# A decoder layer on one core: the setup in another order, and tile gates copied out of their buffer two tiles ahead

### What does this kernel compute?

```
x = x + self_attention(layernorm(x))       # 8 heads of 64, partial rope, compressed + selected + window branch, gated
x = x + cross_attention(layernorm(x), ctx) # 16 heads of 8, keys from 64 context rows and x itself
x = x + experts(layernorm(x))              # 8 experts, the best 2 for each row, 128 -> 512 -> 128
```

### Which lines change?

In the setup SP's list begins with the first tiles of `x`, and a bias load (`b1_raw`) stands ahead of the ten small loads. DVE's statistics and normalised rows of the first sequence stand ahead of its work on weights; the wait for the small loads stands behind the weight products; `kc` stands ahead of `clear_later`. POOL takes the inverse deviation before the block masks, and rope and norms before the window masks and `select`; the zeroing of `a_OT` and `a_LT` comes behind all of these, and counts in `consts_ready`, so that later waits for that semaphore have other numbers. In the experts DVE copies target rows and gates of a tile into eight small buffers in `dve_low`, two tiles ahead of their use, and SP's load waits only for `xlo_ready` of tile t-4.

```diff
-        self.idu = f("idu", [self.OBUF, 2], U32)
+        self.idu, self.gate = f("idu", [2 * self.OBUF, 2], U32), f("gate", [2 * self.OBUF, 2])
 def dve_low(self, dve, t):
+        g, xs = t % (2 * self.OBUF), self.xs[:, t % self.XBUF, :, :]
         dve.wait_ge(self.xhi_ready, t + 1)
+        dve.tensor_copy(self.idu[:, g, :], xs[:, :, 0])
+        dve.tensor_copy(self.gate[:, g, :], xs[:, :, 1])
 def dve_rows(self, dve, st, t, e):
-        dve.tensor_copy(self.idu[:, b, :], xs[:, :, 0])
-            last = dve.tensor_scalar(self.ost[:, b, s, :], o32[:, s, :], xs[:, s, 1:2], None, ALU.mult)
+            last = dve.tensor_scalar(self.ost[:, b, s, :], o32[:, s, :], gate[:, s:s + 1], None, ALU.mult)
 def sync(self, sp):                                   # of the experts
             if t >= self.XBUF:
-                sp.wait_ge(self.XT_ps, t - self.XBUF + 1)
-                sp.wait_ge(self.o_ready, t - self.XBUF + 1)
+                sp.wait_ge(self.xlo_ready, t - self.XBUF + 1)
 def vector(self, dve):                                # of the self-attention
-        for what in ("stats", "hn", "hTlo"):
+        for what in ("stats", "hn"):
             self.dve_early(dve, st, 0, what)
+        self.k.self_vector_first(dve)                 # wait for the weights, aKV_hi, aKV_lo, wqcT
+        self.dve_early(dve, st, 0, "hTlo")
+        self.k.self_vector_products(dve)              # WQ_hi, WQ_lo, Weff, b1
         self.clear_probs(dve)
+        self.k.self_vector_small(dve)                 # wait for the small loads
...
         self.dve_front(dve, None, 0, 0, "QSlo")
+        self.dve_front(dve, None, 0, 0, "kc")
         self.k.clear_later(dve)
-        for what in ("kc", "vc", "cg"):
+        for what in ("vc", "cg"):
 def gpsimd(self, pool):                               # of the self-attention
-        pool.memset(self.OT[:, :, :, :], 0.0)
-        pool.memset(self.LT[:, :], 0.0)
-        self.pool_rstd(pool, 0)
-        self.k.self_pool_windows(pool)
+        pool.wait_ge(self.k.self_small, 16 * self.k.SELF_SMALL)
         self.pool_rope(pool, 0)
         self.pool_query_norms(pool, 0)
         self.pool_key_norms(pool, 0)
+        self.k.self_pool_windows(pool)
         self.k.self_pool_select(pool)
+        pool.memset(self.OT[:, :, :, :], 0.0)
+        pool.memset(self.LT[:, :], 0.0).then_inc(self.k.consts_ready, 1)
 def sync_setup(self, sp):
+        sp.dma_start(self.x_all[:, t0:t0 + first, :], self.x_v[:, 0:first, :]).then_inc(self.x_loaded[0], 16)
         self.self_sync(sp)
-        sp.dma_start(self.x_all[:, t0:t0 + first, :], self.x_v[:, 0:first, :]).then_inc(self.x_loaded[0], 16)
-        self.self_sync_small(sp)
         sp.dma_start(self.b1_raw[:, :], ap["L0_ffn_b1"].rearrange("e (c p) -> (e c) p", p=P))\
             .then_inc(self.b1_loaded, 16)
+        self.self_sync_small(sp)
```

More of the change, by code:

```diff
@@ L434, in dve_rows @@
     def dve_rows(self, dve, st, t, e):
-        b, xs = t % self.OBUF, self.xs[:, t % self.XBUF, :, :]
+        b, gate = t % self.OBUF, self.gate[:, t % (2 * self.OBUF), :]
         if t >= self.OBUF:
             dve.wait_ge(self.sent[b], 32 * (t // self.OBUF))
-        dve.tensor_copy(self.idu[:, b, :], xs[:, :, 0])
         dve.wait_ge(self.o_ps, t + 1)
@@ L477, in gpsimd @@
             for s in range(2):
-                pool.indirect_dma_start(k.y_dram[:, :], bass.IndirectOffsetOnAxis(ap=self.idu[:, b, s:s + 1], axis=0),
+                pool.indirect_dma_start(k.y_dram[:, :], bass.IndirectOffsetOnAxis(ap=self.idu[:, t % (2 * self.OBUF), s:s + 1], axis=0),
                                         self.ost[:, b, s, :], None, bounds_check=2 * self.N - 1, oob_is_err=False)\
@@ L927, in tensor @@
             self.pe_front(pe, 0, 0, j)
-        pe.wait_ge(self.k.consts_ready, 5)
+        pe.wait_ge(self.k.consts_ready, 6)
         for h in range(self.AHEAD):
@@ L1800, in tensor @@
     def tensor(self, pe):
-        for what in ("hT", "q", "K"):
+        for what in ("q", "K"):
             self.pe_early(pe, 0, what, first=True)
+        pe.wait_ge(self.k.consts_ready, 2)
         for what in ("QT", "KT", "V", "cg", "vc"):
@@ L1892, in vector @@
         self.k.vector_later(dve)
+        dve.wait_ge(self.k.consts_ready, 2)
         self.dve_front(dve, rope, 0, 0, "rope")
@@ L1908, in vector @@
         dve.wait_ge(self.k.x_loaded[1], 16)
-        dve.wait_ge(self.k.consts_ready, 3)
+        dve.wait_ge(self.k.consts_ready, 5)
         dve.wait_ge(self.k.cleared, 3)
@@ L1959, in scalar @@
         self.act_tail(act, 0, 1, 0)
-        act.wait_ge(self.k.consts_ready, 3)
+        act.wait_ge(self.k.consts_ready, 5)
         act.wait_ge(self.k.cleared, 2)
@@ L2158, in self_tensor @@
         last.then_inc(self.self_T_ps, 1)
+        self.selfatt.pe_early(pe, 0, "hT", first=True)
         pe.wait_ge(self.self_T, 2)
@@ L2168, in self_scalar, with self_vector_first @@
         act.copy(self.wogT[:, :, :].rearrange("p c d -> p (c d)"), self.ps[0:64, 1, :]).then_inc(self.self_T, 1)
-    def self_vector(self, dve):
+    def self_vector_first(self, dve):
         ps, st = self.ps, self.self_dst
-        H, NB = SelfAttention.H, self.S // SelfAttention.CR
         dve.wait_ge(self.self_loaded, 16 * self.SELF_LOADS)
@@ L2179, in self_vector, with self_vector_small @@
         dve.tensor_copy(self.wqcT[:, :], ps[0:32, 2, 0:P]).then_inc(self.self_T, 1)
+    def self_vector_small(self, dve):
+        st, NB = self.self_dst, self.S // SelfAttention.CR
         dve.wait_ge(self.self_small, 16 * self.SELF_SMALL)
@@ L2350, in gpsimd_setup @@
                                    base=0, pattern=[[-1, P]], channel_multiplier=1))
-        pool.tensor_copy(self.ident16[:, :], self.identF[:, :])
-        pool.tensor_copy(self.identB[:, :], self.identF[:, :]).then_inc(self.consts_ready, 1)
         pool.memset(self.minus_half[:, :], -0.5)
@@ L2355, in gpsimd_setup @@
         pool.memset(self.one_row[:, :], 1.0)
+        pool.tensor_copy(self.ident16[:, :], self.identF[:, :])
+        pool.tensor_copy(self.identB[:, :], self.identF[:, :]).then_inc(self.consts_ready, 1)
+        self.selfatt.pool_rstd(pool, 0)
         self.self_pool_blocks(pool)
@@ L2401, in vector_setup @@
         dve.memset(self.pad_row[:, :, 1:], 0.0).then_inc(self.cleared, 1)
-        self.self_vector(dve)
-        dve.wait_ge(self.b1T_ready, 1)
-        dve.tensor_copy(self.b1_sb[:, :], self.ps[:, 7, 0:self.E * self.C]).then_inc(self.b1_ready, 1)
         dve.wait_ge(self.x_loaded[0], 16)
-        dve.wait_ge(self.consts_ready, 2)
+        dve.wait_ge(self.consts_ready, 1)
     def clear_later(self, dve):
@@ L2434, in tensor_setup @@
         pe.wait_ge(self.b1_ready, 1)
-        pe.wait_ge(self.consts_ready, 2)
     def tensor_later(self, pe):
@@ L2444, in scalar_setup @@
         self.self_scalar(act)
+        self.selfatt.act_early(act, 0, "hT")
         act.wait_ge(self.b1_ready, 1)
@@ L2472, in _ @@
             dve.wait_ge(self.cleared, 3)
-            dve.wait_ge(self.consts_ready, 6)
+            dve.wait_ge(self.consts_ready, 7)
             dve.wait_ge(self.small_loaded, 16 * self.SMALL)
@@ L2490, in _ @@
             self.tensor_later(pe)
-            pe.wait_ge(self.consts_ready, 6)
+            pe.wait_ge(self.consts_ready, 7)
             pe.wait_ge(self.ffn_split.sem, self.ffn_split.value(self.E, 0))
```

6 lines of the change are left out of this document (5 added, 1 removed).

### What does the profiler show before the change?

The page is one execution under the profiler, slowest core; times in us unless marked ns, Lnnn a source line. Parts: engine busy times, 40 slices in busy tenths (PEclk is TensorE's granted clock), DMA queues, the critical chain, the costliest instruction groups (busy, mean ns, idle before and its releaser), DMA issues.

```text
span 1340.2 us, 34698 instructions
## 1 busy us (share of the span) xinstructions
PE 1132.7 (85%) x13651; PEld 781.9 (58%) x13651; DVE 938.0 (70%) x3517; ACT 574.4 (43%) x1305; POOL 321.9 (24%) x422
## 2 busy tenths in 40 slices
PE   2599999999999999997788888888887887399892
PEld 1256666666666666665455555555554554288782
DVE  4588888888888888885477776777777767233334
ACT  1144444444444444441354444545444444155451
POOL 6222122112111111113000122030313113345552
PEclk9999999899999999997688888888888888599996
DMA  4000000000000007992000000000000000122225
GB/s 111 1 2 10 2 10 2 10 2 10 2 10 2 10 2 162 201 201 38 4 2 2 3 16 13 6 18 2 18 2 18 8 11 18 32 64 70 69 67 190
DMA packets 61248, 47.52 MB, mean 35 GB/s; under 512 B 6318, under 2 KB 55377, under 8 KB 60577
## 3 DMA queue, kind: packets, MB, share of 16 engines
q1 hardware_dynamic: 56496, 36.71, 13.0%
q0 software_dynamic: 4592, 8.60, 2.0%
HBM read 17.57 MB, written 28.64 MB: 34 GB/s over the span
## 4 chain that ended last, share of the span: by engine, by line
PE 64%; DVE 22%; DMA 5%; issue 3%; POOL 2%; ACT 2%; SPq 1%; POOLq 0%; DVEq 0%; ACTq 0%
PE ps L1656 5%; PE ps L1579 4%; DVE x_mneg L778 4%; PE ps L686 4%; PE ps L768 4%; DMA f_xs<-sorted_rows 3%; DVE x_mneg L777 3%; PE ps L1634 3%; PE ps L1632 3%; PE ps L849 3%; PE ps L380 3%; PE ps L1785 3%; PE ps L1629 2%; PE ps L1668 2%; PE ps L1637 2%
## 5 line engine op out<-in xcount | busy, mean ns | idle before, releaser
L838 ACT ACTIVATE x_E<-ps 128x512 f32<-128x512 f32 x256 | 152.4, 608 | 68.1 <-PE ps L818 66.3
L777 DVE TENSOR_REDUCE x_mneg<-ps 128x1 f32<-128x192 f32 x262 | 92.4, 353 | 100.8 <-PE ps L762 99.9
L768 PE MATMUL ps<-x_QM,x_KT 32*128 32x256 f16 (+2 forms) x771 | 108.0, 250 | 24.7 <-DVE x_QM L803 11.9
L778 DVE TENSOR_REDUCE x_mneg<-ps 128x1 f32<-128x320 f32 x262 | 125.9, 481 | 0.0
L768 PE MATMUL ps<-x_KT,x_QT 24*128 24x192 f16 (+1 forms) x524 | 110.9, 295 | 0.8 <-issue 0.8
L1555 POOL TENSOR_TENSOR a_rope<-a_qraw,rope_sb 128x144 f32<-128x144 f32 x36 | 18.1, 501 | 378.5 <-ACT a_sq L1511 378.5
L1645 ACT ACTIVATE a_E<-ps 128x512 f32<-128x512 f32 x128 | 77.2, 603 | 72.3 <-PE ps L1637 72.3
L1675 ACT COPY a_OT<-ps 128x448 f32<-128x448 f32 x65 | 34.6, 532 | 147.6 <-PE ps L1656 147.6
L478 POOL DMA_INDIRECT expert_rows<-f_ost,f_idu x78 | 76.9, 985 | 81.7 <-DVE f_ost L447 69.0
L768 PEld LDWEIGHTS ps<-x_QM,x_KT 32*128 32x128 f16 x771 | 55.1, 96 | 65.3 <-DVE x_QM L803 20.6
L1579 PE MATMUL ps<-a_KT,a_QT 128*64 128x128 f16 (+3 forms) x660 | 82.1, 233 | 0.0
(11 more groups left out here) (363 smaller groups left out, 2964.4 us busy)
## 6 DMA issues: line engine op xcount, KB each, us to landing
sorted_rows<-pad_row SPq DMA_DIRECT2D x8, 2080.0 KB, 28.7
f_xs<-sorted_rows SPq DMA_DIRECT2D x39, 130.0 KB, 2.2
f_y<-expert_rows SPq DMA_DIRECT2D x4, 1024.0 KB, 5.8
ffn_raw<-in_L_ffn_W_dram SPq DMA_DIRECT2D x8, 256.0 KB, 2.7
out_dram<-f_y SPq DMA_DIRECT2D x8, 256.0 KB, 5.4
expert_rows<-f_ost,f_idu POOLq DMA_INDIRECT x78
sorted_rows<-r_rows,r_posu POOLq DMA_INDIRECT x64, 2.3
ctx_all<-in_ctx_dram SPq DMA_DIRECT2D x1, 512.0 KB, 6.7
```

The costliest lines, as they stand in the source:

```text
L768: pe.matmul(out, weights, moving, start=start, stop=False, skip_group_check=True)
L777: dve.tensor_reduce(m[:, 0:1], S[:, 0:192], AX.X, ALU.max, negate=True)
L778: dve.tensor_reduce(m[:, 1:2], S[:, 192:512], AX.X, ALU.max, negate=True)\
L838: act.activation(self.E32[:, u % 2, h % 4, :], self.t_bank(h), ACT.Exp).then_inc(self.exp_done.sem, 1)
```

### How long did it take before?

| | |
|---|---|
| time, median of 3 runs | 1339.04 us |
| the profiled execution | 1341.94 us |
| its span, first to last instruction | 1340.2 us |
| PE busy in the span | 85% |
| DVE busy | 70% |
| ACT busy | 43% |
| POOL busy | 24% |

### What was expected?

It took late loads to hold PE in the experts and a chain of single steps to bound the setup; 12.9 us (experts) plus 6.2 us (setup) gave 19.1 us off 1339.04, forecast 1320.0 us, range 1313 to 1328.

### Faster or slower?

The edit saved 1.3% of the run time.

The changed kernel took 1323.91 us (median of 4 runs, 1320.98 to 1324.43) against 1339.60 us for the kernel before: ratio 0.9871, 95% interval [0.9842, 0.9901]. The forecast was 1320.0 us, range 1313 to 1328, faster. Direction and range were right; the time is 3.9 us above the forecast (a gain of 15.7 us where the sum gave 19.1), and in the first pair of profiles the two terms of the sum were wrong in opposite directions.

A forecast was written before the change was run, and what follows sets the result against it.

The forecast's parts named there:

- the two terms of the sum: Experts 12.9 us and setup 6.2 us faster, together 19.1 us.
- POOL not in the way: Experts: POOL needs 2.3 us a tile, under the pace; the rival, POOL setting the pace, 1326.7 us, had chance 0.09.
- the copies hidden behind the first tile: Experts: DVE's added copies delay `f_xlo` by up to 0.3 us, covered by 2.07 us except at the first tile.
- 3.37 us a tile: Experts: PE's pace once loads no longer hold it, instead of a mean of 3.775 us a tile.
- 14.2: Experts: upper bound of the gain in us, from the paces, 35 x (3.775 - 3.37); the waits gave 11.1.
- 13.2: Experts: gain in us taken between 11.1 and 14.2, nearer the paces; less 0.3 it gives 12.9.
- Setup up to `qn`: Setup: `q` near 14.6, rope at the context's landing at 28.25, `qn` at 30.16, 5.2 us earlier.
- `QSlo`: Setup: it loses 2.9 us beside POOL's `select`, possible 0 to 4.4, and ends at 37.2, 5.2 us earlier.
- POOL's zeroing of `a_OT`: Setup: 3.51 us on POOL beside DVE's zeroing costs between nothing and 3.5 us; taken as nothing.
- about 1: Setup: gain in us if the `a_OT` zeroing works against it, instead of 6.2.
- Only moved in time: Self-attention loop, cross-attention and routing keep their instructions and only move in time.
- The rival on the clock: Experts: TensorE without pauses is granted clock 0.8, a tile takes 4.21 us, total 1348.1 us; chance 0.05.

The follow-up runs named there:

- c2: The kernel before, unchanged, run once more for a second profile: 1343.26 us.
- e5: e3 with VectorE's late weight splitting and wait for the context moved from ahead of rope to behind `QSlo`: 1318.11 us against 1340.01 for the kernel before.
- e4: Changed kernel with the first sequence's `a_kcg` scaling as a two-input SCALAR_TENSOR_TENSOR instead of a TENSOR_SCALAR: 1322.78 us, ratio 0.9858 to the kernel before.
- e7: Changed kernel with two token buffers in the experts instead of four: 1322.36 us, ratio 0.9869 to the kernel before.
- e3: Changed kernel with POOL's zeroing of `a_OT` and `a_LT` moved ahead of its rope: 1320.48 us, ratio 0.9843 to the kernel before.
- e6: e5 with `clear_later` in three pieces at idle places and e4's two-input form of `a_kcg`: 1315.75 us against 1340.01 for the kernel before.
- c1: The changed kernel, unchanged, run again for a second profile: 1324.25 us against 1341.15 for the kernel before.
- e1: The kernel before with only the changed expert stage, its setup as it was: 1326.79 us against 1340.93 for the kernel before.
- e2: The changed kernel with the expert stage of before, so only the new setup: 1339.15 us against 1340.93 for the kernel before.

### Why was the prediction right or wrong?

**Experts, direction and mechanism right, the new pace misread.** Waits gone, SP waiting for `f_xlo`, POOL not in the way, the copies hidden behind the first tile: all as forecast. The step that failed is the pace "3.37 us a tile", read from the pair behind a wait of 1.80 us. An unbroken PE takes 3.315, in all nine profiles with the earlier loads, and 35 x 0.055 = 1.9 us come on top of the 14.2 that I had as the upper bound. From the fourth tile to the last it is 132.13 against 1288.33 - 1172.30 = 116.03 us, 16.1 less. Against that profile the choice of 13.2 was too low. But the pace of the kernel before is no constant, which I took it to be: 3.775 us a tile in its first profile and 3.683 in c2. Against c2 the 35 tiles gain 128.92 - 116.03 = 12.9 us, the forecast's own number, by luck of the run. From first to last tile the kernel before took 140.6 us in the first profile and 136.8 in c2.

**Setup up to `qn`, right.** `q` at 14.78 (forecast 14.6), rope at 28.96 behind the context (28.3), `qn` at 30.71 with no wait for `a_rq` (30.16). That the context is the next limit is shown by e5: without it rope starts at 20.54.

**`QSlo`, mis-sized.** I took 2.9 us of waiting for `select`, within 0 to 4.4. It was 0 in the first profile and 3.4 in e4 and e7. The mechanism held; its value is not one number but one of two, and the mean that I took occurs in neither.

**The term that failed: "POOL's zeroing of `a_OT` ... between nothing and 3.5 us, and I take nothing, since both only write".** It cost 3.7 us. VectorE's MEMSETs are indeed not held (`a_E` in e3), but they did not lie beside POOL's zeroing at all: that ended at 42.93, and the first of them, `x_QS`, started at 43.33. What lay beside it was `a_kcg`, which I had not looked for there. I had used one half of the rule that e6 cites, on instructions with two inputs, and not the half on `tensor_scalar`. The "about 1" that I gave for the setup with `a_OT` against it doesn't follow either: 6.2 less 3.5 is 2.7. With 3.7 for that term, the 6.2 us become 2.5, plus the 2.9 not lost at `select`: 5.4, against 4.06 measured at `vc`. The rest is `qn`, 0.55 us later than forecast behind a context that landed 0.7 late, 0.3 us more from there to the end of `QSlo`, and `a_kc`, held 0.4 us by the end of `select` (0.56 us in place of 0.17).

**"Only moved in time", wrong for one run.** The stretch between setup and experts has the same instructions, and still took 1.8 us more. In the loop it goes with the clock, by the table above, and c2 shows that it is no fixed cost of the change. The rival on the clock named the wrong place: in the experts the granted clock was 0.97 over the stage and 1.00 from 1180 us on.

So 19.1 forecast, 17.8 in the first pair of profiles: 4.1 - 1.8 + 15.6 - 0.1. That the sum came near is partly luck, +2.7 in one term against -2.1 and -1.8 in two others. The second pair, c1 against c2, divides 21.8 us otherwise: 4.3 at `vc`, 5.4 between there and the experts, 12.0 in the experts, 0.1 behind. The setup's share is thus nearly the same in both pairs, and the two others move by 7.2 and 3.6 us without any change of the programs. By medians, e1 (the experts alone) is 14.1 us faster than before and e2 (the setup alone) 1.8, with an interval that holds 4 and also nothing.

### What carries over to other kernels?

Ask of a load that is waited for how long ahead it is issued, and compare that with its landing time: freeing its buffer at the last early reader (or adding one buffer) was worth the whole gap here between the mean pace and the pace of an unbroken engine. Read that pace from a pair of tiles with no wait ahead of it. When work is moved onto GpSimd beside VectorE, list each VectorE instruction in that stretch by its form, the small ones too: one on 8 elements was held for the whole length of a 3.5 us MEMSET. Where two such waits exclude each other by a few tenths of a microsecond, forecast both cases, and don't explain a difference in the middle of a program, nor divide a gain among its stages, before the same kernel has been profiled twice.

### What did the runs show of the hardware?

- A VectorE TENSOR_SCALAR of 128x8 elements took 3.89 us beside GpSimd's MEMSETs of 3.50 and 0.51 us, and 0.17 us without them; a SCALAR_TENSOR_TENSOR of the same size beside a MEMSET took 0.17, and a MEMSET of 128x2048 its usual 1.76.
- In a loop where PE was busy 0.96 to 0.98 of the time, TensorE fell to its lower level (1.2 GHz) in short stretches at distances of 34 us or a multiple, about the time of one sequence of the loop; they cost 18.8 to 25.6 us of clock time by run, and the loop's length goes with them by 0.87 us per us, over a range of 5.9 us between profiles with the same instructions there.
